# A fused adaLN block with routing, mixture of experts and FP4 feed-forward: smaller matrix products, a last scaling on VectorE, and four new engine orders

**Profiler page.** One profiled execution on the slowest core, in us unless ns is written; L12 is line 12 of the kernel. 1 busy time (PEld: TensorE's weight loads), 2 busy tenths in 40 slices (PEclk: granted clock), 3 DMA queues, 4 the chain that ended last, 5 costly groups with the idle time before them and its releaser, 6 DMA issues.

```text
span 252.9 us, 4589 instructions
## 1 busy us (share of the span) xinstructions
PE 226.4 (90%) x1485; PEld 184.2 (73%) x1490; DVE 196.5 (78%) x641; ACT 128.6 (51%) x337; POOL 76.2 (30%) x97
## 2 busy tenths in 40 slices
...
DMA packets 9078, 12.00 MB, mean 47 GB/s; under 512 B 1160, under 2 KB 5208, under 8 KB 9056
## 3 DMA queue, kind: packets, MB, share of 16 engines
q1 hardware_dynamic: 8032, 9.62, 11.4%
...
## 4 chain that ended last, share of the span: by engine, by line
PE 43%; DVE 39%; issue 8%; POOL 4%; ACT 2%; DMA 1%; SPq 0%; DVEq 0%; POOLq 0%
PE up_ps L1004 16%; PE aux_ps L1004 14%; PE down_ps L1004 10%; DVE acc L925 4%; DVE qa L724 4%; DVE q_am L711 3%; PE aux_ps L1007 3%; DVE hh L981 2%; DVE hh L977 2%; DVE qa L715 2%; DVE qa L725 2%; POOL out_dram L501 2%; DVE q_ri L713 2%; DVE stats L681 2%; DVE ffa L957 2%
## 5 line engine op out<-in xcount | busy, mean ns | idle before, releaser
L620 ACT ACTIVATE h1T<-up_ps,par 128x256 f32<-128x256 f32 (+1 forms) x160 | 57.2, 431 | 43.5 <-PE up_ps L1004 22.2
L1004 PE MATMUL down_ps<-w_s,h1T 128*128 128x128 f32 x512 | 66.5, 278 | 9.1 <-DVE acc L925 7.0
L1004 PEld LDWEIGHTS down_ps<-w_s,h1T 128*128 128x128 f32 x512 | 62.0, 191 | 17.0 <-issue 15.8
L1004 PE MATMUL up_ps<-n2T,w_s 128*128 128x256 f32 (+1 forms) x320 | 64.7, 342 | 0.3 <-ACT h1T L620 0.3
L1004 PEld LDWEIGHTS up_ps<-n2T,w_s 128*128 128x128 f32 x320 | 50.5, 193 | 5.2 <-issue 0.5
L444 POOL TENSOR_TENSOR rstd<-veps,half_pow 128x2 f32<-128x2 f32 (+3 forms) x17 | 14.6, 861 | 73.5 <-DVE veps L686 73.4
L925 DVE SCALAR_TENSOR_TENSOR acc<-down_ps,gate,acc 128x128 f32<-128x128 f32 x64 | 20.1, 345 | 13.2 <-PE down_ps L1004 12.6
L516 ACT ACTIVATE qb<-qa 128x704 f32<-128x704 f32 (+5 forms) x20 | 11.3, 570 | 24.2 <-DVE qa L715 24.2
L1004 PE MATMUL up_ps<-lower,ones_b 128*128 128x512 bf16 x93 | 23.2, 380 | 0.2
L1004 PE MATMUL aux_ps<-w_guT,h2T 128*128 128x352 f32 x64 | 21.6, 461 | 0.2 <-issue 0.2
L450 POOL TENSOR_TENSOR h2q<-qa,q_sc 128x256 f32<-128x256 f32 (+2 forms) x8 | 6.0, 749 | 45.4 <-PE aux_ps L1007 26.1
(11 more groups left out here) (169 smaller groups left out, 339.6 us busy)
## 6 DMA issues: line engine op xcount, KB each, us to landing
...
```

Of the source, the lines that this page charges most:

```text
L620: last = A.activation(h1T[:, m % 2, hc, 0:n], up_ps[j % UP_BANKS][:, h * n:(h + 1) * n], ACT.Gelu, bias=col("moe_b1", e * HC + hc))
L1004: return nc.tensor.matmul(o, lhsT=l, rhs=r, start=start, stop=stop)
```

**Starting point.**

| what | us |
|---|---|
| median of 3 runs | 255.29 (254.01 to 257.68) |
| profiled execution, its own time | 254.61 |
| span of that execution, first to last instruction | 252.9 |
| TensorE busy | 226.4 (90%) |
| VectorE busy | 196.5 (78%) |
| ScalarE busy | 128.6 (51%) |
| GpSimd busy | 76.2 (30%) |
| mean granted TensorE clock | 0.984 |

**Reference program.**

```python
mod = (silu(c) @ wmod).reshape(8, 6, 1, 128)          # sa, ca, ga, sb, cb, gb
h = layernorm(x) * (1 + ca) + sa
# attention part, on h
scores = relu(h @ modr_w1 + b1) @ modr_w2 + b2         # one score for a token
topk 128 of 256, w = softmax(topk scores)              # in order of rank
tok = chosen tokens, in order of position
n1 = ln(tok);  uv = n1 @ m_in_w;  u, res = halves of uv
u = u * conv_w + conv_b
sp = u @ m_xproj_w;  s = sp[16:32].sum() * sp[-1]      # two numbers a token
tok = tok + (u * s * silu(res)) @ m_out_w
n2 = ln(tok);  gate = top 2 of softmax(n2 @ moe_r_w + b), scaled to sum 1
tok = tok + sum_e gate_e * (gelu(n2 @ w1_e + b1_e) @ w2_e + b2_e)     # e = 0..7
x = x + ga * (h with the chosen tokens replaced by tok * w)
# feed-forward part, on all tokens
h = layernorm(x) * (1 + cb) + sb
x = x + gb * fp4(silu(fp4(h) @ fp4(w_gate)) * (fp4(h) @ fp4(w_up))) @ fp4(w_down)
```

**Modification.**

- **Soft weights.** `rank_m` is bf16, and the exponentials go in as three bf16 parts that sum to the f32 value (`e_parts`). `soft` has 4, 4 and 8 bf16 matmuls of three columns in place of as many in f32 (which run as two instructions each) of one column. `smB` gets five small instructions more a group.
- **Mixing matrix.** `mix` now multiplies n1 by a folded matrix w_mix = (conv_w · w_in) @ w_bc and adds a constant: half the matmuls, and u isn't waited for. New steps `wT` (two transposes, two evictions on ScalarE) and `wM` (four products, two copies on VectorE) make it once.
- **Gates.** `gateT` is one transpose a group, `bias2` one product a group with b2 laid out block by block; b2 is loaded by four small transfers in place of one, behind `w_dn_s` on SP.
- **Units 6 and 7.** Scaling back (`fqs`, `hqs`) and adding x (`out`) are done on VectorE, not GpSimd.
- **Orders.** All four tables are new, with 81 dummy products for 98.

```diff
+ON_DVE = (6, 7)
 PE_ORDER = """
-modh.0.0-1 mod.0.0-1 spare.9.0 hT.0.0 spare.3.1 hr.0.0 spare.2.2 srow.0.0 spare.4.3 scol.0.0 spare.16.4 hT.1.0
+modh.0.0 mod.0.0-1 modh.0.1 spare.23.0 hT.0.0 spare.3.1 hr.0.0 wT.0.0 spare.1.2 srow.0.0 spare.4.3 scol.0.0
...
+def on_dve(step):
+    return step[0] in ("fq", "fqb", "hq", "hqb", "yo", "out") and step[1] in ON_DVE
...
-        rank_m = sb("rank_m", [P, MAXC, P])
+        rank_m = sb("rank_m", [P, MAXC, P], BF16)
+        e_parts = sb("e_parts", [P, CHS, 3], BF16)
...
-            sp.dma_start(b2_s[:], moe_b2[:, :]).then_inc(ld_attn, 16)
...
+                    for t in range(MAXB):
+                        sp.dma_start(b2_s[t * E:(t + 1) * E, t * D:(t + 1) * D], moe_b2[:, :]).then_inc(ld_b2, 16)
...
+                elif kind == "wT":
+                    wait_aux_full(act, kind, a, i, 0)
+                    act.wait_ge(ld_par, 16)
+                    for k in range(KI):
+                        last = A.activation(w_uT[:, k, :], aux(kind, a, i, 0)[:, k * P:(k + 1) * P], ACT.Copy,
+                                            scale=col("conv_w", k))
...
+                if on_dve(key):
+                    link(last)
+                    wait_buffer_free(dve, *key)
+                    scale_back(V, *key).then_inc(qv_ready, 1)
+                else:
+                    last.then_inc(qr_ready, 1)
...
-                    V.tensor_tensor(em[:, cs], e_col[:, cs], sm[4], ALU.mult).then_inc(em_ready, 1)
+                    V.tensor_tensor(em[:, cs], e_col[:, cs], sm[4], ALU.mult)
+                    link(V.tensor_copy(e_parts[:, cs, 0], e_col[:, cs]))
+                    link(V.tensor_tensor(e_rest[:, cs], e_col[:, cs], e_parts[:, cs, 0], ALU.subtract))
+                    link(V.tensor_copy(e_parts[:, cs, 1], e_rest[:, cs]))
+                    link(V.tensor_tensor(e_rest[:, cs], e_rest[:, cs], e_parts[:, cs, 1], ALU.subtract))
+                    V.tensor_copy(e_parts[:, cs, 2], e_rest[:, cs]).then_inc(em_ready, 1)
...
+                    if on_dve((kind, a, i)):
+                        wait_aux_taken(dve, "dn", a, i, 0)
+                        V.tensor_tensor(yo[:, q % 2, 0:t, :], yo[:, q % 2, 0:t, :], xp[:, b:b + t, half, :], ALU.add
+                                        ).then_inc(y_row_v_ready, 1)
...
+                elif kind == "wM":
+                    wait_aux_taken(pe, "wT", 0, 0, 0)
+                    pe.wait_ge(bc_ready, 1)
+                    for k in range(KI):
+                        mm(o[:, 0:2], w_uT[:, k, :], w_bc[:, k, :], k == 0, k == KI - 1)
+                    for k in range(KI):
+                        last = mm(o[:, 2:4], col("conv_b", k).broadcast_to([P, P]), w_bc[:, k, :], k == 0, k == KI - 1)
...
-                            last = mm(o[:, 24 + b:25 + b], rank_m[:, c, :], e_col[:, c0 + c:c0 + c + 1], h == 0, h == 1)
+                            last = mm(o[:, 32 + 3 * b:35 + 3 * b], rank_m[:, c, :], e_parts[:, c0 + c, :], h == 0, h == 1)
...
                     for t in range(nb):
-                        for k in range(KI):
-                            last = mm(o[:, 2 * t:2 * t + 2], uT[:, k, t * P:(t + 1) * P], w_bc[:, k, :], k == 0, k == KI - 1)
+                        last = mm(o[:, 2 * t:2 * t + 2], n1T[:, t * P:(t + 1) * P], w_mix[:])
...
-                    for t in range(nb):
-                        last = turn(o[0:E, t * P:(t + 1) * P], gate[:, b0 + t, :])
-                    full(last, *key)
+                    full(turn(o[0:nb * E, 0:P], gate[:, b0:b0 + nb, :].rearrange("p t e -> p (t e)")), *key)
...
-                    for t in range(nb):
-                        last = mm(o[:, t * D:(t + 1) * D], gateT[:, t * P:(t + 1) * P], b2_s[:])
-                    full(last, *key)
+                    pe.wait_ge(ld_b2, MAXB * 16)
+                    full(mm(o[:, 0:nb * D], gateT[0:nb * E, :], b2_s[0:nb * E, 0:nb * D]), *key)
```

More of the change, by code:

```diff
@@ L73 @@
[L73 to L75 removed]
+modh.0.0 mod.0.0-1 modh.0.1 spare.23.0 hT.0.0 spare.3.1 hr.0.0 wT.0.0 spare.1.2 srow.0.0 spare.4.3 scol.0.0
+wM.0.0 spare.14.4 place.0.0 spare.2.5 hT.1.0 spare.3.6 hr.1.0 perm.0.0-1 srow.1.0 spare.4.7 scol.1.0 n1.0.0
+spare.3.8 mix.0.0 inproj.0.0-3 hT.2.0 spare.1.9 hT.2.1 place.1.0 attn.0.0 hr.2.0 perm.1.0 srow.2.0 perm.1.1
@@ new lines @@
+spare.3.10 n2.0.0 n1.1.0 scol.2.0 up.0.0-1 mix.1.0 logits.0.0 inproj.1.0-3 up.0.2 place.2.0 down.0.0 up.0.3
+down.0.1 perm.2.0 up.0.4 perm.2.1-2 attn.1.0 gateT.0.0 up.0.5 bias2.0.0 up.0.6 perm.2.3 down.0.2-3 n1.2.0 up.0.7
+down.0.4-5 inproj.2.0 up.0.8 down.0.6-7 up.0.9 inproj.2.1 up.0.10 n2.1.0 up.0.11 logits.1.0 down.0.8-9 up.0.12
+down.0.10-11 inproj.2.2 up.0.13-14 inproj.2.3 soft.0.0 down.0.12 gateT.1.0 up.0.15 down.0.13 mix.2.0 up.1.0-1
+down.0.14-15 attn.2.0 up.1.2-3 down.1.0-1 bias2.1.0 wqT.0.0 up.1.4 h2T.0.0 wqT.0.1 up.1.5 down.1.2-3 up.1.6
```

248 lines of the change are left out of this document (141 added, 107 removed).

**Estimate beforehand.** VectorE was taken to bound the front and first chunk, TensorE the rest, one chain through all engines the tail. Terms +2.8, +0.7, -8.4 and -3.5 took 254.6 to 246.2 us; range 240 to 253, likeliest 244.5 to 250.

**Effect.** New time over old: 0.965, so faster.

The change takes 245.93 us (median; 245.63 to 247.99) where the kernel before takes 254.99 (254.01 to 257.68) beside it: a ratio of 0.965, interval 0.957 to 0.973. Faster, by 3.5%; the forecast was 246.2. The profiled execution has 245.69 us and a span of 243.9.

What follows compares the result with a forecast made beforehand.

Steps and rivals of the forecast that it cites:

- the front: Up to the end of n2B.0: mod.0.1 ahead of lnB.0 makes h later, so n2B.0 ends 2.75 later; term +2.8.
- the first chunk: End of n2B.0 to the eighth acc: 54.2 us after 53.5, waits 3.3 for 2.1, work 0.5 less; term +0.7.
- the rest: Experts after the first chunk: TensorE sets the pace, its work falls 6.7 and the half clock goes; term -8.4.
- the tail: After the last down: an earlier root and scaling on VectorE bring the issue to about 244.0 for 247.55; term -3.5.
- the stop: First chunk: gelu.0.0 behind sign.2 and a table load holds up.0.2 to 50.7; yA.1 waits about 2.4 us.
- the early root: Tail: rsf.7 ahead of out.4.0 on GpSimd gives unit 7's root within 1 us of veps; -1.4.
- the first rival: Front: the late front costs nothing, VectorE's waits stay at 5.9; 243.5 us, chance 0.17.
- the third rival: Rest: VectorE becomes the bound, its 22.8 us of waits stay, term +5.1 in place of -8.4; 259.7 us, chance 0.09.
- Half clock: Rest: the slow stretch at 101.36 should go, as the run of tiny matmuls is shorter and broken up; 1.7 us.
- the second rival: First chunk: the stop at the first gelu grows, TensorE falls to half clock, the rest gains half; 252.1 us, chance 0.21.
- the TensorE term: Rest: soft.1 and soft.2 become cheaper on TensorE with bf16 weights; together -1.95, between 0 and 3.1 us.
- the fourth rival: Rest: bf16 saves nothing, so the sum loses 1.95 and perhaps the clock's 1.7; up to 249.9, no separate chance given.

Runs made afterwards that it cites:

- e9: The changed kernel with the start as before: mod.0.1 behind lnC.0 on VectorE, modh.0.0-1 ahead of mod on TensorE, 9 dummies for 23; 246.62 us, ratio 0.963.
- e10: The changed kernel with one product repeated in 8 of the 32 up steps of chunks 1 and 2, adding TensorE work only; 247.28 us, ratio 0.966.
- e4: The changed kernel with tanh.1.0-1 moved on ScalarE to right behind sign.2, ahead of the first gelu; 247.27 us, ratio 0.962.
- e6: The changed kernel with tanh.1 ahead of the first gelu, expl.0 right behind expc.0, and place.2 ahead of up.0.2; 245.12 us, ratio 0.964.
- e12: The changed kernel with ScalarE's tanh, u and exponentials ahead of the first gelu, TensorE's order and dummies rearranged, hqm.6 ahead of fqm.7; 245.74 us, ratio 0.958.
- e1: The changed code in the old kernel's four orders, with only the new steps wT and wM put in; 257.43 us, ratio 1.0055 to the kernel before.
- e5: The old kernel's code in the four new orders, without wT and wM, mix placed behind u; 249.42 us, ratio 0.977.
- e2: The changed kernel with the soft weights in f32 as before, exponentials as one column, no splitting on VectorE; 246.59 us, ratio 0.963.
- e8: The changed kernel with ten dummy products of 512 columns on TensorE ahead of up.0.2; 245.57 us, ratio 0.963.
- e3: The changed kernel with scaling back and the last addition of units 6 and 7 on GpSimd again; 247.43 us, ratio 0.966.
- e7: The changed kernel with hqm.6 on ScalarE ahead of fqm.7 and h2T.7; 245.22 us, ratio 0.961.

**Why the prediction was right, step by step.**

**The total was right by errors that cancel, which is luck.** Against the forecast the front and the first chunk came out 3.1 us better (1.9 and 1.2), the rest 1.0 worse and the tail 1.45 worse. Of its signs the stop, the 127.4 us from the eighth `acc` to the last `down` and the early root came; the first `up` (42.1 for 43 to 45), the eighth `acc` (93.1 for 95 to 98) and the end (23.4 us from the last `down`, for 21 to 22) did not.

**Front: mechanism wrong, at the lower bound (0.8 for 2.75).** The step that failed is "Its waits I place as ... 0.9 for `scol.0`, 0.5 for `place.0`". h did come at 14.1, as forecast. But VectorE, its steps shifted too, got through `lnA.2` only at 19.1, when the product for `scol.0` was already there: neither wait existed. That is 1.4 of the 1.9; the other 0.5 lies in the steps that were summed. This is the first rival in the front, and e9 bears it out. In other executions of this same front a wait at `scol.0` does stand (1.99 us in e10, 0.86 in e4), but behind products and dummies at half clock and not behind h (last section).

**First chunk: stop right, chunk 1.2 too long.** `up.0.2` at 48.9, the table load, the wait of 2.36 at `yA.1` and 0.67 at `lgB.0` were foreseen; the chunk took 53.0 where 54.2 were summed. The term that was mis-sized is VectorE's work: with gaps over 0.15 us counted as waits in both traces, the waits grew by 1.4 (forecast 1.2) and the work shrank by 1.9 (forecast 0.5). What was not seen is that the stop is no price that one edit can take back: with one wait removed the next step in VectorE's order waits (e4, e6, e12). The Trainium skill, ScalarE: Activation LUTs (Rules for kernel authors), says to do all of one table set before switching; the traces have 14 loads in the change, 12 in e6 and 8 in e12, each 1.28 us, and chunks of 53.0, 52.3 and 53.1. In these three it was not the number of loads that set the chunk.

**Rest: nearly the right number (-7.4 for -8.4), wrong cause.** The step that failed is "TensorE sets the pace", and with it the sum of -6.7 of its work. The change in TensorE's work through the code moves the rest by nothing (e1, e5) or 0.4 (e2), and added work by 0.3 us a us (e10). The number held because most of the sum (`inproj.2`, `mix.2`, the exchange with the tail) was a move by the orders, and because the orders took VectorE's waits away: by the view of waits they fall in this stage from 24.0 us to 11.6, while the rest of its time grows from 111.2 to 116.2. With the code alone (e1) they are 22.7, with the orders alone (e5) 12.6. The largest of them, before:

```profile
DVE acc L925 <- PE down_ps L1004: 9.9, 9, 2.3
DVE hh L977 <- ACT gth L653: 5.7, 4, 2.4
DVE qa L724 <- ACT qb L516: 2.7, 5, 0.7
DVE acc L916 <- PE aux_ps L1004: 2.6, 1, 2.6
DVE lg L891 <- PE aux_ps L1004: 2.1, 1, 2.1
```

and in the change:

```profile
DVE acc L993 <- PE down_ps L1076: 7.3, 9, 2.3
DVE hh L1045 <- ACT gth L702: 2.8, 1, 2.8
```

So the third rival had asked the right question (do VectorE's waits stay?) with the wrong answer. Which of the moves took which wait was not tried one by one; that stays open.

**Half clock (-1.7): gone from the rest, and no gain of it is seen there.** e1 has no such stretch in its rest either (its clock falls earlier, from 90.0 to 93.4, in the chunk) and is as long there as before (135.1 for 135.2). What made the clock fall at 101.36 stays open: f32 `soft` in e2 did not bring it back, but there the products of `mix.2` no longer follow it. Of the second rival the fall at the stop came true and its price did not (e8).

**bf16: the TensorE term was sized too small, and its price in time too large.** From its first product to the next step's, `soft.1` took 0.24 us for 0.46 forecast and `soft.2` 0.34 for 0.70, which is 2.5 us saved for 1.95. The eight bf16 products of `soft.2` start at 169.46 and the next step at 169.66, 25 ns each, where the forecast had taken 60; the eight f32 instructions of the earlier trace rows took 0.99:

```profile
169.46 0.34 PE L1076 MATMUL aux_ps<-e_parts,rank_m 128*128 128x3 bf16 x8
169.66 1.14 PE L1076 MATMUL down_ps<-w_s,h1T 128*128 128x128 f32 x8
```

But e2 puts 0.4 us on the rest, not 2.5: nearly the fourth rival's effect, hidden by the orders' gain.

**Tail: -2.05 for -3.5.** The root came 1.5 earlier after the last `acc` (forecast 1.4): it ended 2.14 us behind it, for 3.60 in the earlier trace rows.

```profile
222.45 0.61 POOL L505 TENSOR_TENSOR rstd<-veps,half_pow 128x1 f32<-128x1 f32 x1 [2.71 <-DVE veps L735]
```

The scaling and the last addition on VectorE gave 1.7 (e3). The step that failed is `hh.7` at 236.1 "with `hh.6` and `hq.6` no longer in its way": `hqb.6` and the scaling behind it were in its way, the one late and the other stretched; e7 gives 1.2 back and has the forecast tail within 0.3.
